# A transformer-like block on one core: another order of the first attention and of the last layers, and SiLU as one function for the last three tiles

## The diff under test

In the start, all four first `a0` units come directly after the first projections, the second half of the queries is read by ScalarE instead of VectorE, the layernorm of batch 1 comes after them, its transpose and projection move into the first slot, and five of the ten `warm` units go; GpSimd computes batch 1's inverse root later. In the first attention the transposes `t0` of the next batch come after one `o0` unit instead of before, and `d0` divides only its first 128 columns at once and the rest one slot later. The first batch of `a1` uses eight PSUM banks instead of six. In the last layer most units move one slot forward. Its last three tiles use ScalarE's `Silu` instead of `Tanh`, so that VectorE makes one pass instead of two; the function's table is asked for ahead of them. For the last two tiles the matmuls of the passed-through tokens (`rest`) come ahead of `ht`.

```diff
 
     step("moments", (0, 0))
     step("norm", (0, 0))
-    warm(3)
+    warm(2)
     small("xt0", (0,), "a", everything)
     small("k0", (0, 0), "a", everything)
     small("q0", (0, 0), "v", everything)
     small("k0", (0, 1), "a", everything)
+    for u in range(4):
+        two("a0", (0, u), "v", everything)
+    small("q0", (0, 1), "a", everything)
+    small("k0", (1, 0), "a", everything)
+    warm(2)
     step("moments", (0, 1))
-    two("a0", (0, 0), "v", everything)
-    two("a0", (0, 1), "v", everything)
-    warm(2)
-    small("q0", (0, 1), "v", everything)
+    small("t0", (0, 0), "v", everything)
     step("norm", (0, 1))
-    small("k0", (1, 0), "a", everything)
-    two("a0", (0, 2), "v", everything)
-    warm(2)
-    small("xt0", (1,), "a", everything)
-    two("a0", (0, 3), "v", everything)
-    small("q0", (1, 0), "a", everything)
-    warm(2)
-    small("t0", (0, 0), "v", everything)
     warm(1)
 
...
     dense = {
-        (0, 0): [("v0", (0,), "a"), ("k0", (1, 1), "a"), ("moments", (0, 2), "")],
+        (0, 0): [("xt0", (1,), "a"), ("v0", (0,), "a"), ("q0", (1, 0), "a"), ("k0", (1, 1), "a"),
+                 ("moments", (0, 2), "")],
         (0, 1): [("q0", (1, 1), "a"), ("t0", (0, 1), "v"), ("kd", (), "a"), ("norm", (0, 2), ""), ("moments", (0, 3), "")],
         (0, 2): [("bv0", (), "v"), ("xt0", (2,), "a"), ("v0", (1,), "a"), ("qd", (2,), "a"), ("norm", (0, 3), "")],
-        (0, 3): [("xt0", (3,), "a"), ("t0", (1, 2), "v"), ("qd", (3,), "a")],
+        (0, 3): [("xt0", (3,), "a"), ("qd", (3,), "a")],
         (1, 0): [("v1", (4, 0), "a")],
...
         (2, 0): [("g1", (0,), "a"), ("v1", (5, 1), "a")],
         (2, 1): [("v1", (6, 0), "a"), ("w0", (1,), "v"), ("moments", (1, 1), "")],
         (2, 2): [("v1", (6, 1), "a"), ("norm", (1, 1), ""), ("v1", (7, 0), "a")],
-        (2, 3): [("v1", (7, 1), "a"), ("xt1", (1,), "a"), ("t0", (3, 2), "v")],
+        (2, 3): [("v1", (7, 1), "a"), ("xt1", (1,), "a")],
...
             two("a0", key, "v", narrow0)
+        if g == 1 and b:
+            step("d0_rest", (b - 1,))
         scores(b, g)
         for key in due[-1:]:
             two("a0", key, "v", narrow0)
@@ -207,6 +204,8 @@
         if g:
             small("o0", (b, g - 1), "a", narrow0)
         if g == SETS - 1:
+            if b + 1 < B:
+                small("t0", (b + 1, 2), "v", narrow0)
             small("o0", (b, g), "a", narrow0)
         if g == 0 and b:
             small("d0", (b - 1,), "v", narrow0)
...
         for qt in range(TB):
-            double("a1", (0, c, qt), "v", wide)
-        place(beside[c], wide)
+            double("a1", (0, c, qt), "v", everything)
+        place(beside[c], everything)
         if c + 2 < pairs:
-            small("q1", (0, c + 2), "a", wide)
+            small("q1", (0, c + 2), "a", everything)
     step("parts1", (0,))
...
     ends = {5: [("inverse1", (0, 0), "")], 9: [("inverse1", (0, 1), "")], 14: [("inverse1", (1, 0), "")],
-            17: [("inverse1", (1, 1), "")], 21: [("inverse1", (2, 0), "")], 23: [("inverse1", (2, 1), "")],
-            29: [("route", (2, 0), "")], 31: [*scales(3, 0, 1)]}
+            17: [("inverse1", (1, 1), "")], 21: [("inverse1", (2, 0), "")], 25: [("w1", (2,), "v")],
+            29: [("route", (2, 1), "")], 31: [("ht", (4,), "a"), *scales(3, 0, 1)]}
     at_slot(8, *scales(0, 0, 1))
     at_slot(12, *scales(0, 2, 3))
     at_slot(13, ("w1", (0,), "v"))
@@ -315,16 +315,15 @@
     at_slot(20, ("relu", (0,), "A"), ("weigh", (0,), ""), *gate_up(1), *scales(1, 3))
     at_slot(21, ("ht", (0,), "a"), ("w1", (1,), "v"), ("weigh", (1,), ""))
     at_slot(22, ("norm", (3, 1), ""), ("ht", (1,), "a"), part("pass", 0))
-    at_slot(23, ("f3", (0,), "v"), ("f3", (1,), "v"))
-    at_slot(24, ("xt3", (1,), "a"), *scales(2, 0))
-    at_slot(25, ("rt", (1,), "a"), ("shift", (1,), "A"), *scales(2, 1, 2))
-    at_slot(26, ("w1", (2,), "v"), ("route", (1, 0), ""))
-    at_slot(27, ("norm", (3, 2), ""), ("route", (1, 1), ""), part("gates", 1), *gate_up(2), ("weigh", (2,), ""))
-    at_slot(28, ("xt3", (2,), "a"), ("relu", (1,), "A"), *gate_up(3), ("weigh", (3,), ""), ("ht", (2,), "a"))
-    at_slot(29, ("rt", (2,), "a"), ("shift", (2,), "A"), part("pass", 1), ("ht", (3,), "a"), ("f3", (2,), "v"),
-            ("inverse1", (3, 0), ""))
-    at_slot(30, ("route", (2, 1), ""), part("gates", 2), *gate_up(4), ("weigh", (4,), ""), ("f3", (3,), "v"))
-    at_slot(31, ("relu", (2,), "A"), ("ht", (4,), "a"))
+    at_slot(23, ("xt3", (1,), "a"), ("f3", (0,), "v"), ("f3", (1,), "v"), ("inverse1", (2, 1), ""))
+    at_slot(24, ("rt", (1,), "a"), ("shift", (1,), "A"), *scales(2, 0))
+    at_slot(25, ("route", (1, 0), ""), *scales(2, 1, 2))
+    at_slot(26, ("route", (1, 1), ""), part("gates", 1), ("norm", (3, 2), ""), *gate_up(2), ("weigh", (2,), ""))
+    at_slot(27, ("xt3", (2,), "a"), ("relu", (1,), "A"), *gate_up(3), ("weigh", (3,), ""), ("ht", (2,), "a"))
+    at_slot(28, ("rt", (2,), "a"), ("shift", (2,), "A"), part("pass", 1), ("ht", (3,), "a"), ("f3", (2,), "v"))
+    at_slot(29, ("f3", (3,), "v"), ("route", (2, 0), ""), ("inverse1", (3, 0), ""))
+    at_slot(30, part("gates", 2), *gate_up(4), ("weigh", (4,), ""))
+    at_slot(31, ("relu", (2,), "A"))
 
     def nothing_ahead(n):
 
...
     t = NT - 2 * TB
+    step("table", (2,), "a")
     small("gu", (t + 1,), "av", (2, 3, 4, 5))
     small("w1", (B - 1,), "v", narrow1[::3])
+    warm(2)
     place([("swish", (t + 1,), ""), ("weigh", (t + 1,), ""), ("norm", (3, B - 1), ""), part("pass", B - 2),
-           ("ht", (t + 1,), "a")], everything)
-    warm(2)
-    place([("xt3", (B - 1,), "a"), ("f3", (t,), "v"), ("rt", (B - 1,), "a"), ("route", (B - 1, 0), ""),
-           ("route", (B - 1, 1), ""), ("f3", (t + 1,), "v")], everything)
+           ("ht", (t + 1,), "a"), ("xt3", (B - 1,), "a"), ("f3", (t,), "v"), ("rt", (B - 1,), "a"),
+           ("route", (B - 1, 0), ""), ("route", (B - 1, 1), ""), ("f3", (t + 1,), "v")], everything)
     t = NT - TB
     place([("gates", (B - 1,), ""), ("gu", (t,), "av"), ("gu", (t + 1,), "av"), ("through", (t,), "A"),
            ("through", (t + 1,), "A"), ("swish", (t,), ""), ("weigh", (t,), "")], everything)
     for i in range(TB):
         small("cv", (t + i,), "v", everything)
-    place([("ht", (t,), "a"), ("swish", (t + 1,), ""), ("weigh", (t + 1,), ""), ("ht", (t + 1,), "a")],
-          everything)
-    for i in range(TB):
-        step("f3", (t + i,))
+    step("rest", (t,), "-")
+    place([("ht", (t,), "a"), ("swish", (t + 1,), ""), ("weigh", (t + 1,), "")], everything)
+    step("rest", (t + 1,), "-")
+    step("f3", (t,))
+    small("ht", (t + 1,), "a", everything)
+    step("f3", (t + 1,))
     return units
 
...
                         continue
-                    who = "v" if kind == "q0" and b == 0 else "a"
+                    who = "v" if (kind, b, u // 4) == ("q0", 0, 0) else "a"
                     pe.wait_ge(sem(f"{kind}_read_{who}"), when_read[kind, (b, u // 4), who])
                 for qt in range(TB):
...
 
+            def rest(o, t):
+                pe.wait_ge(sem("through_ready"), t - NT + TB + 1)
+                for i in (t, t - NT + TB):
+                    matmul(bank(o, slice(0, D)), ident, xs[2][:, i, :], start=False, stop=False)
+
             def f3(o, t):
                 if t < NT - TB:
                     pe.wait_ge(sem("conv_ready"), t // TB + 1)
                     matmul(bank(o, slice(0, D)), conv[:, t * P:(t + 1) * P], ident, stop=False)
-                else:
-                    pe.wait_ge(sem("through_ready"), t - NT + TB + 1)
-                    for i in (t, t - NT + TB):
-                        matmul(bank(o, slice(0, D)), ident, xs[2][:, i, :], start=False, stop=False)
                 pe.wait_ge(sem("ht_read_a"), t + 1)
                 for c in range(2):
                     mm = matmul(bank(o, slice(0, D)), hidt[t % 2][:, c * P:(c + 1) * P],
...
 
                         act.wait_ge(sem("gu_read_v"), t - 1)
-                    nc.scalar.activation(gu_t[t % 2], bank(o, slice(0, 256)), ACT.Tanh,
-                                         scale=0.5).then_inc(sem("gu_read_a"), 1)
+                    if t < late_tiles:
+                        ins = nc.scalar.activation(gu_t[t % 2], bank(o, slice(0, 256)), ACT.Tanh, scale=0.5)
+                    else:
+                        ins = nc.scalar.activation(gu_t[t % 2], bank(o, slice(0, 256)), ACT.Silu)
+                    ins.then_inc(sem("gu_read_a"), 1)
                 elif kind == "ht":
                     t = key[0]
...
             nc.gpsimd.memset(v0[:, :, :, :].rearrange("p t h e -> p (t h e)"), 1.0).then_inc(sem("v0_ones"), 1)
             pool.wait_ge(sem("v0_ones"), 1)
-            inverse_root(0, 1)
-            pool.wait_ge(sem("rstd_ready"), 2)
             nc.gpsimd.memset(q0_sb[:, 2:4, :, :].rearrange("p b g s -> p (b g s)"), 0.0).then_inc(
                 sem("rest_filled"), 1)
```

(37 more changed lines are left out.)

## What the kernel has to compute

```python
# x, ctx: (4, 256, 128); layernorm before each of the four layers, each added to x
x = x + attn0(layernorm(x), ctx)     # 16 heads of 8; softmax over 256 keys
x = x + ffn0(layernorm(x))           # weights merged for each batch by a gate; GELU
x = x + attn1(layernorm(x), ctx)     # 16 heads of 64; 256 keys and 128 memory keys
x = x + moe(layernorm(x))
# moe, for each token:
scores = sigmoid(x @ Wr); top 2 of 8 -> cw
hid = silu(x @ Wg) * (x @ Wu)                       # 4 experts, 64 wide
routed = sum_e cw[e] * (hid[e] @ Wd[e]) + (cw[4] + cw[6]) * x + cw[7] * relu(x)
out = routed + causal_conv4(x)
```

## The kernel as it stood

| what | value |
|---|---|
| time, median of three | 357.8 us |
| profiled execution: its own time | 358.58 us |
| profiled execution: span of the records | 356.5 us |
| PE busy / PE weight load busy | 330.9 us (93%) / 214.7 us (60%) |
| DVE / ACT / POOL busy | 213.3 / 172.0 / 131.9 us |
| chain that ended last | PE 77%, DVE 18%, issue 3%, POOL 1% |
| PE busy at 41.23 to 60.00 us of the span | 17.55 of 18.77 us, granted clock 0.91 |
| PE busy at 60.00 to 80.50 us | 18.07 of 20.50 us |
| PE busy at 321.70 to 332.30 us | 9.31 of 10.60 us |
| PE busy at 340.00 to 345.00 us | 2.47 of 5.00 us |

### Its profile

How to read it: one execution, slowest core, us unless ns; L and a number is a source line. 1 busy time by engine, 2 the same in 40 slices (tenths; PEclk the granted TensorE clock), 3 DMA queues, 4 the chain that set the end, 5 groups by cost and what they waited for, 6 DMA issues and landing times.

```text
span 356.5 us, 7361 instructions
## 1 busy us (share of the span) xinstructions
PE 330.9 (93%) x2792; PEld 214.7 (60%) x2792; DVE 213.3 (60%) x401; ACT 172.0 (48%) x296; POOL 131.9 (37%) x162
## 2 busy tenths in 40 slices
PE   8989888899999999897999999999998989998966
PEld 4555444455566897454566666766654767665644
DVE  1979578784233342779544474564597566548864
ACT  3246456667864014425555556445754327364113
POOL 7711302020202002224555567545462665686020
PEclk9999899999999999999999999999999999999999
DMA  5896200002010000001000102001010021002000
GB/s 163 346 425 231 65 17 1 2 2 61 17 43 3 0 2 1 3 14 45 2 2 4 59 4 61 3 1 62 24 40 2 4 59 32 1 3 82 10 7 22
DMA packets 14114, 17.13 MB, mean 48 GB/s; under 512 B 3841, under 2 KB 12417, under 8 KB 13441
## 3 DMA queue, kind: packets, MB, share of 16 engines
q1 hardware_dynamic: 14080, 16.67, 13.7%
HBM read 15.50 MB, written 1.11 MB: 47 GB/s over the span
## 4 chain that ended last, share of the span: by engine, by line
PE 77%; DVE 18%; issue 3%; POOL 1%; ACT 0%; DVEq 0%; POOLq 0%
PE psum L656 74%; DVE nm L1499 4%; DVE neg_max L1574 4%; DVE rden L1520 1%; PE psum L680 1%; DVE rden L1601 1%; DVE stats L1389 1%; DVE xn L1401 1%; DVE cw_sum L1435 1%; POOL rstd L1253 1%; DVE late_sb L1624 1%; PE psum L963 1%; DVE r_q L1432 1%; PE psum L737 1%; DVE late_sb L1627 0%
## 5 line engine op out<-in xcount | busy, mean ns | idle before, releaser
L1574 DVE TENSOR_REDUCE neg_max<-psum 128x2 f32<-128x768 f32 x64 | 60.1, 956 | 43.0 <-PE psum L656 42.9
L1159 ACT ACTIVATE r_p<-psum 128x1536 f32<-128x1536 f32 x32 | 46.4, 1451 | 44.4 <-PE psum L656 44.3
L656 PE MATMUL psum<-r_q,r_ko 64*128 64x256 f32 x384 | 53.6, 376 | 0.0
L656 PE MATMUL psum<-r_p,r_v 128*32 128x256 f32 (+1 forms) x512 | 52.0, 397 | 0.0
L1252 POOL TENSOR_SCALAR veps<-mv 128x2 f32<-128x2 f32 x16 | 3.7, 229 | 130.1 <-DVE mv L1392 130.1
L1499 DVE TENSOR_REDUCE nm<-psum 128x2 f32<-128x512 f32 x64 | 39.6, 685 | 8.2 <-PE psum L656 8.1
L656 PEld LDWEIGHTS psum<-r_q,r_ko 64*128 64x128 f32 x384 | 42.4, 187 | 2.5
L1354 POOL TENSOR_TENSOR late_sb<-r_p 128x512 f32<-128x512 f32 x21 | 27.3, 1299 | 42.6 <-ACT r_p L1159 34.4
L1093 ACT ACTIVATE r_p<-psum 128x1024 f32<-128x1024 f32 x32 | 31.0, 1021 | 17.1 <-PE psum L656 17.1
L656 PEld LDWEIGHTS psum<-r_p,r_v 128*32 128x32 f32 (+1 forms) x512 | 23.0, 125 | 23.4 <-issue 12.0
L656 PE MATMUL psum<-nmt,r_w 64*128 64x512 bf16 (+1 forms) x128 | 32.8, 323 | 0.0
(11 more groups left out here) (164 smaller groups left out, 552.9 us busy)
## 6 DMA issues: line engine op xcount, KB each, us to landing
r_q<-in_tw SPq DMA_DIRECT2D x4, 1024.0 KB, 15.8
r_q<-inverse_rows SPq DMA_DIRECT2D x24, 128.0 KB, 3.0
late_sb<-in_late SPq DMA_DIRECT2D x1, 1484.0 KB, 10.5
r_ko<-in_mem_k SPq DMA_DIRECT2D x4, 256.0 KB, 4.0
rows_sb<-in_rows SPq DMA_DIRECT2D x1, 836.0 KB, 7.0
r_w<-in_wv SPq DMA_DIRECT2D x1, 512.0 KB, 11.3
r_w<-in_wk SPq DMA_DIRECT2D x1, 512.0 KB, 15.2
r_w<-in_wq SPq DMA_DIRECT2D x1, 512.0 KB, 19.7
```

The costliest lines, as they stand in the source:

```text
L656: return nc.tensor.matmul(o, w, m, start=start, stop=stop, skip_group_check=True)
L1159: nc.scalar.activation(p1[:, n % 2], scores1, ACT.Exp, scale=float(DK1) ** -0.5).then_inc(sem("s1_read_a"), 1)
L1574: signal(nc.vector.tensor_reduce(neg_max1[:, b % 2, qt, :, c], psum[:, o:o + 2, 0:keys], AX.X, ALU.max, negate=True), kind)
```

## Timing with the edit

The edit cost 1.6% of the run time.

The changed kernel took 364.44 us, the median of four executions (361.73, 362.61, 366.26 and 368.91 us), beside 358.03 us for the kernel before on the same chip; the ratio is 1.0157, with a 95% interval of 1.0104 to 1.0209. It is slower, by about 6 us, where 7.5 us less were forecast. Ratios leave out executions that the chip disturbed and medians do not, so a ratio can differ a little from that of the medians beside it.

What follows compares the result with a forecast made beforehand. PE bounds most of the span, so only its waits for VectorE can be removed. The terms 3.3 + 2 + 0.5 + 2.3 - 0.6 take 7.5 us off 357.8: 350.3 us, range 346.5 to 354.5 us.

Steps and rivals of the forecast that it cites:

- the halved division of the first attention, with later transposes: First attention, three batch boundaries: halving the reciprocal and putting `o0` before the transposes saves perhaps 0.7 us each, 2 us.
- one slot forward: Near the end: routing batch 2 one slot earlier removes most of PE's 1.28 us wait, within 2.3 us together.
- The size of the start's gain: Start: first scores begin 4.3 us earlier, about 1 us returns in the first slot, net 3.3 us.
- the eight banks: First batch of `a1`: two more PSUM banks give 0.5 us, since VectorE's own work sets that stage.
- SiLU as one function and the early matmuls: Final chain: one pass of 0.42 us fewer in each of the last two tiles, early `rest` matmuls another 0.4 us.
- the router's `Tanh`: Router near the end: if `Tanh` is not in SiLU's table, a 1.28 us load returns; even odds, 0.6 us.

## Looking back

### Why the prediction was wrong

The main cause of the measured 364.4 us is that the change put three new waits of PE into the kernel, each through a PSUM bank or through VectorE's order; besides, TensorE's clock was at half more often than before. With the three waits taken out and the rest of the change kept (and six banks instead of eight), the kernel took 357.6 us. At equal clock, one such execution at a mean granted clock of 0.99 took 356.1 us where two of the changed kernel at that clock took 361.7 and 362.6: the waits cost some 6 us. From the traces they add up to 6.3 us: twice 1.45 for a division in two halves, 2.04 for an output projection, 1.35 for banks that moved. Step by step:

- The forecast let the halved division of the first attention, with later transposes, save about 0.7 us at each of three batches. That step failed. The second half of the division came two maxima later on VectorE and held its PSUM bank for them, and the bank ring (banks are handed out by a running counter) gave this very bank to the next matmuls: their wait grew from 1.07 to 2.52 us in two batches. With the halves alone the kernel took 364.3 us against 358.4. With filler matmuls in the two waits, the clock stayed full behind them and the best executions took 360.6 us: 2.8 us are waiting, and the rest of the 6 us went with the clock. The later transposes won 0.53 us before the third batch and lost 0.36 before the fourth; before the second, half clock in both kernels hides what they did.
- The forecast let one slot forward remove most of a wait of 1.28 us for routing, near the end. That step failed too. The wait went, but from slot 23 of the second attention, the first that the move touches, to slot 31, its last, it took 43.36 us instead of 41.32. The same move put an output projection ahead of the scale products it needs, which stood behind 1.6 us of routing on VectorE. Putting the products first won 2.04 us, and these slots then took 41.33 us, as before: the move itself is worth nothing there, and behind it a new wait of PE stands, 1.62 us for a division that VectorE does behind the routing. The forecast had looked at the unit that gains, not at the one that now stands where that had stood.
- The forecast saw only time in the start. The start also used two places of the ring of PSUM banks fewer, so 194 units changed their banks, and some 150 us further on units fell on banks still in use: a wait of 1.73 us, 3.25 us instead of 1.90 before the second attention. The new start alone took 361.6 us; with one line that puts the ring back in step, 358.4 us.
- The size of the start's gain was right at full clock, by two errors that cancel: 4.3 us forecast and 5.57 measured for the first scores, 1 us forecast to come back in the first slot and 2.4 measured, so 3.17 us kept where 3.3 were forecast. But in several kernels with the new start the clock fell to half there (20.3 to 23.7 us in that with the start in step), and then 3.8 us came back. Whether the five fillers that went are the reason was not tested. So the new start, in step, is worth nothing in the ratio (1.0002), and 1 us or more at equal clock, by one execution at each level.

Right were the eight banks (0.7 us measured, 0.5 forecast) and the very end: SiLU as one function and the early matmuls made the time from the last exponential to the end of the span 1.15 us shorter (26.55 against 27.70), where 1.24 were forecast for them, and the table load of 1.28 us fell where ScalarE had nothing to do; the router's `Tanh` needed no second one. Without the three waits the rest of the change is worth 4 us at equal clock (354.1 to 354.5 us against 357.7 to 358.9 beside it), so a forecast of 7.5 us was too high even for that.

The clock was not in the forecast at all. The kernel before had a mean granted clock of 0.995 in most executions, the changed one 0.99 to 0.967, and a hundredth of it goes with some 3.7 us here (356.6 us at 1.0, 360.3 at 0.99). Half clock came with three of the four waits of 2.52 us in the two traces that have them, and with neither of the two that were filled. That points to the wait as what can bring it, though it does not always and the traces are few. Why the clock falls in other stretches is open: with only the division undone the kernel took 367.0 us, in every execution, with its trace showing half clock from 115 to 129 us, where the kernel that also puts the scale products first ran the same matmuls at full clock; and the kernel without the three waits, whose executions took from 354.1 to 362.5 us, has the same stretch in the trace of a long one. So the share of the loss that the clock has cannot be given to single parts of the change.

### What to carry to other kernels

Splitting an operation in two to let others past also splits the release of what it reads: look up who gets that buffer next before counting the gain. Where buffers come from a running counter, one unit more or less can renumber those that follow, so keep the counter in step or compare the assignments of the whole schedule. When a consumer moves forward, look at what it consumes on the other engines' queues; and compare kernels of this kind at equal granted clock, by points inside the trace, since the totals differ by more than the edit.

### What the runs showed of the hardware

- Without a new wait near it, the same stretch of 64 narrow matmuls (128x64, fp32) ran in 7.34 us in one kernel and 11.55 us in another, where the clock was 0.51 over a window of 13.6 us from 115.3 us on, though PE was busy for all 13.60 us of it.
- Two scale products of VectorE took 3.07 us while GpSimd was adding key sums (302.17 to 305.15 us of the changed kernel's trace), and 1.42 us in the kernel where GpSimd stood idle for most of them. In the kernel before, one such product took 1.67 us beside a sum of GpSimd's and another 0.68 us while GpSimd was idle. That the one slows the other was not tested by itself.
